# A pipelined attention block on one core, with another order of its steps and another table of PSUM banks

**Profile.** How to read it: one execution, slowest core, us unless ns; L and a number is a source line. 1 busy time by engine, 2 the same in 40 slices (tenths; PEclk the granted TensorE clock), 3 DMA queues, 4 the chain that set the end, 5 groups by cost and what they waited for, 6 DMA issues and landing times. The chain is left out here.

```text
span 548.9 us, 19802 instructions
## 1 busy us (share of the span) xinstructions
PE 531.1 (97%) x6864; PEld 436.3 (79%) x6864; DVE 430.2 (78%) x1395; ACT 418.6 (76%) x1148; POOL 304.5 (55%) x519
## 2 busy tenths in 40 slices
...
DMA packets 42801, 42.16 MB, mean 77 GB/s; under 512 B 16080, under 2 KB 33488, under 8 KB 42704
## 3 DMA queue, kind: packets, MB, share of 16 engines
...
## 5 line engine op out<-in xcount | busy, mean ns | idle before, releaser
L906 ACT ACTIVATE pr<-sm,nb 128x257 f32<-128x257 f32 x256 | 129.4, 508 | 16.2 <-DVE nb L1151 15.6
L1151 DVE CUSTOM_DVE_ANT_0 sm<-x_ps,mbias 128x257 f32<-128x257 f32 x256 | 99.1, 416 | 20.1 <-PE x_ps L1490 20.1
L677 POOL TENSOR_TENSOR cTl<-cx,cTh 128x512 fp32r<-128x512 f32 x64 | 85.1, 1344 | 21.9 <-ACT cTh L795 21.8
L795 ACT ACTIVATE pt<-x_ps 128x512 f32<-128x512 f32 x112 | 66.3, 595 | 12.3 <-PE x_ps L1500 11.9
L1500 PE MATMUL x_ps<-tab,pr 128*128 128x128 f32 x512 | 73.7, 276 | 0.0
L1500 PEld LDWEIGHTS x_ps<-tab,pr 128*128 128x128 f32 x512 | 59.1, 141 | 9.7 <-issue 0.6
L683 POOL TENSOR_SCALAR rv<-mv 128x1 f32<-128x1 f32 x32 | 7.4, 231 | 103.0 <-DVE mv L1012 91.5
L685 POOL TENSOR_TENSOR sr<-sv,halfneg 128x20 f32<-128x20 f32 x16 | 56.7, 3543 | 1.3
L1370 PE MATMUL x_ps<-wvTh,cTh 128*128 128x256 f32 x256 | 57.2, 305 | 0.0
L795 ACT ACTIVATE vv<-x_ps 128x512 f32<-128x512 f32 x64 | 37.9, 592 | 21.1 <-PE o_ps L1515 13.2
L1370 PE MATMUL x_ps<-wvTh,cTl 128*128 128x256 f32 x256 | 51.8, 284 | 0.0
...
## 6 DMA issues: line engine op xcount, KB each, us to landing
...
```

The lines of the kernel that those rows point to most:

```text
L677: g.tensor_tensor(cT[1][:, :, b % BT, :], cx[:, b % BT, :, :], cT[0][:, :, b % BT, :].bitcast(F32), ALU.subtract).then_inc(A_ctl, 1)
L795: return sc.activation(dst, src, ACT.Copy)
L906: sc.activation(pr[:, b % 2, gr, :], sm[:, b % 2, gr, :], ACT.Exp, bias=nb[:, n:n + 1], scale=-1.0, accum_out=st[:, 0, b, gr:gr + 1]).then ...
L1151: v.tensor_tensor_reduce(out=sm[:, b % 2, gr, :], in0=xb(f"S{b}", gr)[:, 0:LK], in1=mbias[:, b, :], scale=1.0, scalar=0.1 * NEG, op0=ALU.a ...
```

**Timings so far.**

- time, median of 3 (lowest to highest): 547.88 us (547.51 to 549.05)
- span of the profiled execution: 548.9 us
- TensorE (PE) busy: 531.1 us, 97%
- VectorE (DVE) busy: 430.2 us, 78%
- ScalarE (ACT) busy: 418.6 us, 76%
- GpSimd (POOL) busy: 304.5 us, 55%
- mean granted TensorE clock: 0.994

**Computes.**

```python
x = x + _L0_xattn_ref(_layernorm(x), ctx_2048, mask_BxS2_bk0, norm_w, wq, wk, wv, wo, wg)
x = x + _L0_attn_ref(_layernorm(x), w_qkv, w_proj, q_gain)
x = x + _L0_ffn_ref(_layernorm(x), w1, w2, w3)

# cross-attention
x = rmsnorm(hidden_states, norm_w)
attn = softmax(where(mask, (x @ wq.T) (memory @ wk.T)^T * HD ** -0.5, -inf))
return sigmoid(x @ wg.T) * ((attn @ (memory @ wv.T)) @ wo.T)
# self-attention: q and k are rms-normed per head and rotated, q times q_gain
attn = softmax(causal(q k^T / sqrt(16)))
return ternary_linear(rms_norm(attn @ v), w_proj)
# feed-forward: bitlinear rounds its input by its row's largest value, and its weight to -1, 0, 1
h = silu(bitlinear(x, w1)) * bitlinear(x, w3)
return bitlinear(h, w2)
```

**Patch.** The lists of steps of all five queues are replaced. The set of operations stays, and so do all instructions but the spare products. The repeated list now reaches into the steps before and after (a leading -1 or 1 is an offset to i). The first list runs to step 6 and the repeated one from there to step 13, where it was 3 and 14; the first list holds steps 4 and 5 in the same order as the repeated one. `BANK` gives other banks, and the uses of the last step (`E_z2`, `E_y`, `E_hT`) have entries of their own. `SPARE` has 250 products where it had 249: in step 16 67 for 87, in step 17 84 for 83, in step 18 99 for 79. The diff, cut to the banks, TensorE's repeated list, VectorE's last steps and the constants:

```diff
@@ -58,14 +58,14 @@
 
 
 BANK = {
-    "V1": (6,), "V2": (3,), "V3": (2,), "V4": (1,), "B_O": (0,), "B_oT": (3,), "B_wo": (5,), "B_xT": (5,),
-    "B_qkv": (5,), "D_QT": (1,), "D_kT": (3,), "D_S": (1,), "D_PV": (4,), "D_yT": (3,), "D_pj": (1,), "C_xT":
-    (6,), "C_z0": (6,), "C_z1": (2,), "C_z2": (6,), "C_hT": (4,), "C_y": (4,), "GATE": (6,), "Q_h": (5,), "Q_q":
-    (0,), "PT00": (3,), "PT01": (4,), "PT10": (4,), "PT11": (0,), "PT20": (4,), "PT21": (6,), "PT30": (5,),
-    "PT31": (6,), "FS0": (0,), "TT0": (2,), "TT1": (0,), "TT2": (6,), "TT3": (6,), "FS1": (1,), "FS2": (0,),
-    "B_st": (5,), "S0": (3, 4, 2, 0,), "S1": (3, 4, 5, 2,), "S2": (0, 2, 5, 1,), "S3": (4, 0, 3, 1,), "P_h": (0,),
-    "P_q": (1,), "P_k0": (2,), "P_k1": (3,), "P_v": (4,), "P_vx": (5,), "K00": (1,), "K10": (1,), "K20": (5,),
-    "K01": (5,), "K11": (0,), "K21": (3,), "P_kx": (6,),
+    "V1": (6,), "V2": (3,), "V3": (2,), "V4": (1,), "B_O": (0,), "B_oT": (5,), "B_wo": (2,), "B_xT": (5,),
+    "B_qkv": (5,), "D_QT": (4,), "D_kT": (3,), "D_S": (1,), "D_PV": (3,), "D_yT": (1,), "D_pj": (1,), "C_xT": (6,),
+    "C_z0": (6,), "C_z1": (2,), "C_z2": (6,), "C_hT": (0,), "C_y": (3,), "GATE": (6,), "Q_h": (5,), "Q_q": (6,),
+    "PT00": (3,), "PT01": (4,), "PT10": (4,), "PT11": (0,), "PT20": (4,), "PT21": (3,), "PT30": (5,), "PT31": (6,),
+    "FS0": (2,), "TT0": (4,), "TT1": (1,), "TT2": (6,), "TT3": (6,), "FS1": (3,), "FS2": (3,), "B_st": (5,),
+    "S0": (4, 3, 2, 0), "S1": (3, 4, 5, 2), "S2": (5, 0, 2, 1), "S3": (3, 4, 0, 1), "P_h": (0,), "P_q": (1,),
+    "P_k0": (2,), "P_k1": (3,), "P_v": (4,), "P_vx": (5,), "K00": (0,), "K10": (1,), "K20": (5,), "K01": (5,),
+    "K11": (0,), "K21": (0,), "P_kx": (6,), "E_z2": (1,), "E_y": (4,), "E_hT": (3,),
 }
 
 
@@ -75,7 +75,7 @@
 
 
 def at_end(i, use):
-    return {"C_z2": "B_qkv", "C_y": "D_QT", "C_hT": "B_O"}.get(use, use) if i == END else use
+    return {"C_z2": "E_z2", "C_y": "E_y", "C_hT": "E_hT"}.get(use, use) if i == END else use
 
 
 def use_of(step):
@@ -90,238 +90,347 @@
...
     "pe": {
...
         "each": [
-            ("S", 0), ("B_st",), ("C_xT",), ("D_QT",), ("D_kT",), ("V", 1), ("D_S",), ("S", 1), ("B_O",),
-            ("C_z", 0), ("K", 1, 0), ("B_oT",), ("K", 1, 1), ("PT", 0, 0), ("B_wo",), ("PT", 0, 1), ("V", 2),
-            ("S", 2), ("PV", 0), ("PT", 1, 0), ("PT", 1, 1), ("GATE",), ("B_xT",), ("C_z", 1), ("S", 3), ("B_qkv",),
-            ("C_z", 2), ("PV", 1), ("D_PV",), ("Q_h",), ("V", 3), ("PT", 2, 0), ("D_yT",), ("K", 2, 0),
-            ("PT", 2, 1), ("Q_q",), ("C_hT",), ("D_pj",), ("PV", 2), ("C_y",), ("K", 2, 1), ("PT", 3, 0),
-            ("PT", 3, 1), ("V", 4), ("PV", 3),
+            (-1, "PT", 3, 1), (-1, "PV", 2), ("S", 0), (-1, "V", 4), ("C_xT",), ("B_st",), (-1, "PV", 3), ("D_QT",),
+            ("D_kT",), ("V", 1), ("D_S",), ("B_O",), ("S", 1), ("C_z", 0), ("K", 1, 0), ("B_oT",), ("PT", 0, 0),
+            ("PT", 0, 1), ("B_wo",), ("K", 1, 1), ("V", 2), ("S", 2), ("PV", 0), ("PT", 1, 0), ("B_xT",),
+            ("PT", 1, 1), ("GATE",), ("C_z", 1), ("B_qkv",), ("S", 3), ("C_z", 2), ("PV", 1), ("D_PV",), ("Q_h",),
+            ("V", 3), ("K", 2, 0), ("D_yT",), ("PT", 2, 0), ("PT", 2, 1), ("C_hT",), ("Q_q",), ("D_pj",), ("C_y",),
+            ("K", 2, 1), ("PT", 3, 0),
         ],
...
     "dve": {
...
         "last": [
...
-            (15, "C_q", 2), (15, "PT", 2, 1), (15, "D_yT"), (15, "B_qkv"), (15, "C_y"), (16, "B_den"), (16, "B_o1"),
-            (16, "B_comb"), (15, "D_pj"), (16, "B_comb2"), (15, "D_xstats"), (16, "B_O"), (16, "D_scale"),
-            (16, "B_fin"), (15, "D_xq", 0), (15, "D_xq", 1), (16, "D_kT"), (15, "D_xq", 2), (16, "B_wo"),
-            (16, "B_x1"), (16, "D_S"), (16, "D_mx"), (16, "B_norm"), (16, "C_z", 0), (16, "D_s3"), (16, "C_h", 0),
-            (16, "B_xT"), (16, "C_z", 1), (16, "D_dn"), (16, "C_h", 1), (16, "D_p3"), (16, "C_z", 2), (16, "D_p4"),
-            (16, "C_h", 2), (16, "B_qkv"), (16, "B_rope"), (16, "C_q", 0), (16, "C_q", 1), (16, "C_q", 2),
-            (16, "D_yT"), (16, "C_y"), (16, "D_pj"), (17, "D_scale"), (16, "D_xstats"), (17, "D_kT"),
-            (16, "D_xq", 0), (16, "D_xq", 1), (16, "D_xq", 2), (17, "D_S"), (17, "D_mx"), (17, "D_s3"),
-            (17, "C_z", 0), (17, "C_h", 0), (17, "D_dn"), (17, "C_z", 1), (17, "D_p3"), (17, "C_h", 1),
-            (17, "C_z", 2), (17, "C_h", 2), (17, "C_q", 0), (17, "D_p4"), (17, "C_q", 1), (17, "C_q", 2),
-            (17, "D_yT"), (17, "C_y"), (17, "D_pj"), (17, "D_xstats"), (17, "D_xq", 0), (17, "D_xq", 1),
-            (17, "D_xq", 2), (18, "C_z", 0), (18, "C_h", 0), (18, "C_z", 1), (18, "C_h", 1), (18, "C_z", 2),
-            (18, "C_h", 2), (18, "C_q", 0), (18, "C_q", 1), (18, "C_q", 2), (18, "C_y"),
...
+            (15, "C_y"), (16, "B_den"), (16, "B_comb"), (16, "B_o1"), (15, "D_pj"), (16, "B_comb2"),
+            (15, "D_xstats"), (16, "B_O"), (16, "D_scale"), (16, "B_fin"), (15, "D_xq", 0), (15, "D_xq", 1),
+            (16, "D_kT"), (16, "B_wo"), (15, "D_xq", 2), (16, "B_x1"), (16, "D_S"), (16, "B_norm"), (16, "D_mx"),
+            (16, "C_z", 0), (16, "D_s3"), (16, "C_h", 0), (16, "B_xT"), (16, "C_z", 1), (16, "D_dn"), (16, "C_h", 1),
+            (16, "D_p3"), (16, "C_z", 2), (16, "D_p4"), (16, "C_h", 2), (16, "B_qkv"), (16, "C_q", 0),
+            (16, "C_q", 1), (16, "C_q", 2), (16, "D_yT"), (16, "B_rope"), (17, "D_scale"), (16, "C_y"), (16, "D_pj"),
+            (16, "D_xstats"), (17, "D_kT"), (16, "D_xq", 0), (16, "D_xq", 1), (16, "D_xq", 2), (17, "D_S"),
+            (17, "D_mx"), (17, "D_s3"), (17, "C_z", 0), (17, "C_h", 0), (17, "D_dn"), (17, "C_z", 1), (17, "C_h", 1),
+            (17, "D_p3"), (17, "C_z", 2), (17, "D_p4"), (17, "C_h", 2), (17, "C_q", 0), (17, "C_q", 1),
+            (17, "C_q", 2), (17, "D_yT"), (17, "C_y"), (17, "D_pj"), (17, "D_xstats"), (17, "D_xq", 0),
+            (17, "D_xq", 1), (17, "D_xq", 2), (18, "C_z", 0), (18, "C_h", 0), (18, "C_z", 1), (18, "C_h", 1),
+            (18, "C_z", 2), (18, "C_h", 2), (18, "C_q", 0), (18, "C_q", 1), (18, "C_q", 2), (18, "C_y"),
...
-FIRST, LAST = 3, TILES - 2
+FIRST, LAST = 6, 13
 
 
 
 EARLY = 25
 SPARE = {
-    (16, "D_QT", 0): 8, (16, "D_kT", 0): 5, (16, "D_S", 0): 2, (16, "C_z", 0): 5, (16, "B_xT", 0): 7,
-    (16, "C_z", 2): 8, (16, "D_PV", 0): 18, (16, "D_yT", 0): 5, (16, "C_hT", 0): 25, (16, "D_pj", 0): 1,
-    (16, "C_y", 0): 3, (17, "D_kT", 0): 12, (17, "D_S", 0): 7, (17, "C_xT", 0): 6, (17, "C_z", 0): 5,
-    (17, "C_z", 2): 11, (17, "D_PV", 0): 32, (17, "D_yT", 0): 5, (17, "C_hT", 0): 2, (17, "D_pj", 0): 3,
-    (18, "C_xT", 0): 30, (18, "C_z", 0): 5, (18, "C_z", 2): 9, (18, "C_hT", 0): 30, (18, "C_y", 0): 5,
+    (16, "B_oT", 0): 4, (16, "D_S", 0): 2, (16, "C_z", 0): 5, (16, "B_xT", 0): 4, (16, "B_qkv", 0): 13,
+    (16, "D_PV", 0): 14, (16, "D_yT", 0): 3, (16, "C_hT", 0): 18, (16, "C_y", 0): 4, (17, "D_kT", 0): 6,
+    (17, "D_S", 0): 9, (17, "C_xT", 0): 7, (17, "C_z", 0): 5, (17, "C_z", 2): 12, (17, "D_PV", 0): 23,
+    (17, "D_yT", 0): 3, (17, "C_hT", 0): 15, (17, "C_y", 0): 4, (18, "C_xT", 0): 41, (18, "C_z", 0): 5,
+    (18, "C_hT", 0): 51, (18, "C_y", 0): 2,
 }
 
 
 def at_each(eng, i):
 
-    return [(i, step) for step in SCHEDULE[eng]["each"]]
+    return [(i + step[0], step[1:]) if isinstance(step[0], int) else (i, step) for step in SCHEDULE[eng]["each"]]
 
 
 def listed(eng, part):
```

More of the change, by code:

```diff
@@ L92 @@
         "first": [
[10 rows of a table removed]
[L103 to L107, removed]
@@ new lines @@
+            (3, "K", 2, 0), (3, "D_yT"), (3, "PT", 2, 0), (3, "PT", 2, 1), (3, "C_hT"), (3, "Q_q"), (3, "D_pj"),
+            (3, "C_y"), (3, "K", 2, 1), (3, "PT", 3, 0), (3, "PT", 3, 1), (3, "PV", 2), (4, "S", 0), (3, "V", 4),
+            (4, "C_xT"), (4, "B_st"), (3, "PV", 3), (4, "D_QT"), (4, "D_kT"), (4, "V", 1), (4, "D_S"), (4, "B_O"),
+            (4, "S", 1), (4, "C_z", 0), (4, "K", 1, 0), (4, "B_oT"), (4, "PT", 0, 0), (4, "PT", 0, 1), (4, "B_wo"),
+            (4, "K", 1, 1), (4, "V", 2), (4, "S", 2), (4, "PV", 0), (4, "PT", 1, 0), (4, "B_xT"), (4, "PT", 1, 1),
@@ new lines @@
+            (4, "GATE"), (4, "C_z", 1), (4, "B_qkv"), (4, "S", 3), (4, "C_z", 2), (4, "PV", 1), (4, "D_PV"),
[3 rows of a table added]
+            (5, "D_S"), (5, "B_O"), (5, "S", 1), (5, "C_z", 0), (5, "K", 1, 0), (5, "B_oT"), (5, "PT", 0, 0),
+            (5, "PT", 0, 1), (5, "B_wo"), (5, "K", 1, 1), (5, "V", 2), (5, "S", 2), (5, "PV", 0), (5, "PT", 1, 0),
+            (5, "B_xT"), (5, "PT", 1, 1), (5, "GATE"), (5, "C_z", 1), (5, "B_qkv"), (5, "S", 3), (5, "C_z", 2),
+            (5, "PV", 1), (5, "D_PV"), (5, "Q_h"), (5, "V", 3), (5, "K", 2, 0), (5, "D_yT"), (5, "PT", 2, 0),
@@ L134 @@
[L134 to L137, removed]
+            (12, "PT", 3, 1), (12, "PV", 2), (13, "S", 0), (12, "V", 4), (13, "C_xT"), (13, "B_st"), (12, "PV", 3),
@@ new lines @@
+            (13, "D_QT"), (13, "D_kT"), (13, "V", 1), (13, "D_S"), (13, "B_O"), (13, "S", 1), (13, "C_z", 0),
```

(115 more changed lines are left out.)

179 lines of the change are left out of this document (100 added, 79 removed), and 96 rows, old and new, of the table SCHEDULE.

**Outcome.** The edit cost 1.8% of the run time.

The changed kernel took 558.9 us (median of 4 runs, 556.58 to 560.3) where the kernel before, run beside it, took 548.46 us (547.51 to 549.23). The ratio is 1.0185, with a 95% interval of 1.0149 to 1.0221: 1.85% slower. The profiled execution took 559.61 us; its span is 557.8 us.

What follows compares the result with a forecast made beforehand. TensorE was taken to bound the middle, with gains left at the edges: 547.9 - 1.0 (fill) - 2.0 - 0.3 + 0.5 (drain), about 545.1 us; 545.3 us was taken, with a range of 541.5 to 548.8 us.

Steps and rivals of the forecast that it cites:

- a better fill: Fill, 20 to 40 us: TensorE idle 2.2 us; an order suiting loads and copies better may give back about 1 us.
- an unchanged middle: Stretch 100 to 140 us: TensorE busy 39.84 of 40 us, so no order can take out more than a few tenths.
- a shorter drain: Last tile's chain through VectorE sets the end: 2.0 us and 0.3 us gained, C_hT about 0.5 us later.
- The strongest way to a slower time: Twelve middle tiles: quarter-microsecond waits, 3 us in all; unimproved fill and drain, 551 us; slower by over 0.3%: chance 0.14.
- B_rope's wait for the root on GpSimd: Drain, step 16: C_q and D_yT, about 2 us of VectorE work, fill B_rope's wait for the 3.5 us root; gain 2 us.
- The earlier transpose in step 17: Drain: D_p4 issued about 1 us earlier, but low half of yT follows the same VectorE work; gain 0.3 us at most.
- The 51 spares of step 18: Drain: 51 spares ahead of C_hT where there were 30; C_hT may start about 0.5 us later.

**Why the prediction was wrong.**

The prediction gave 545.3 us, 541.5 to 548.8 us, as a sum of a better fill (-1.0 us), an unchanged middle, and a shorter drain (-2.0, -0.3 and +0.5 us). Measured were 558.9 us against 548.46 us. The main cause is two collisions that the new orders make. In the fill a load of context stands in the load queue behind a load that waits 8.6 us for VectorE, and TensorE stands still for 4.39 us for want of it. In eleven middle tiles a subtraction on GpSimd overlaps VectorE's work; the subtraction xn there took 1.37 us in ten of them, and 0.35 us once the overlap was gone, and a read that TensorE waits for comes late by as much. With one load step and one ScalarE step moved, and all the rest of the change kept, the kernel took 546.4 us, 0.56% under the kernel before (ratio 0.9944, 0.9907 to 0.998) and 12.3 us under the changed kernel on the same chip.

**The fill: forecast -1 us, measured +6.6 us up to the end of the third tile (tile 2).** This is the step that failed by most. The estimate was read from the old idle time alone (2.2 us between 20 and 40 us), as if a new order could only give some of it back; the new load order was not followed. In it the context of item 2 of the second tile stands behind a load of x, and that load waits 8.6 us for VectorE. Two weights of 704 KB come ahead of it as well. ScalarE's list has the cast of that context ahead of the copy that frees bank 4, so ScalarE stood 4.92 us and TensorE 4.39 us, and after the wait TensorE's granted clock was at its lower level (1.2 GHz) for 3.41 us, some 1.7 us of work. With that one load moved ahead, the kernel took 551.33 us (ratio to the kernel before 1.0022, for 1.0185); with only the weights moved behind it, 551.61 us. So ScalarE's list and the new bank cost nothing at that place once the context is in time. About half of the 6.6 us is idle time of TensorE (7.1 us for 3.9 us between 20 and 100 us, from the windows) and about half the two new stretches of half clock (3.4 us of work). The second of them, at 76 us, follows a wait of 1.9 us for GpSimd, which no run took away. The forecast gain did not come even with the load moved ahead: TensorE was then idle 4.6 us between 20 and 100 us, for 3.9 us in the kernel before.

The Trainium skill says of this, in TensorE: Matmul & The Clock Gate, What's actually happening, that the throttled state is the default and that activity releases it. The traces agree: the four profiles with a wait of 4.4 us to 5.1 us there show a half clock that begins during it or at its end (at 41.6 us to 45.4 us), and the three with the load or the weights moved show none between 20 us and 67 us. Shorter waits did so only at times: a wait of 1.9 to 2.8 us for GpSimd, between 65 us and 76 us in all seven profiles of the changed kernel and its variants, was followed by a stretch of half clock in five of them.

**The middle: forecast no change, measured +3.6 us over ten tiles.** The prediction said that no order can take more than a few tenths of a microsecond out of 40 us there, since TensorE was busy 99.6%. That holds for gains; the step that failed is that the sum then carried the middle at zero, with nothing for a loss. The strongest way to a slower time was named as a new wait of a quarter of a microsecond a tile through order and banks. Such a wait came (0.38 us before B_xT, TensorE's transpose of xn; the tile 0.3 us longer), but it was given too small a chance. GpSimd's subtraction `cTl` of 1.28 us, which starts when ScalarE's cast CT 5 is done, now overlaps VectorE's xn = x - mean: xn took 1371 ns in the median (436 ns before), and 348 ns once CT 5 was moved behind two steps. The new list of VectorE also has xn ahead of the read of the bank that TensorE needs next, so that this read is late by the same microsecond. With the cast's move alone the kernel took 553.13 us and a middle tile 30.4 us; with B_xT moved back in TensorE's order instead, it took 574.17 us and a tile 32.2 us, because the next step waits for the next bank of the same reader. The new banks alone therefore do not make the loss. That the old banks, or xn in its old place on VectorE, would have hidden the long xn is possible; no run tried it.

The Trainium skill, in SBUF — State Buffer, Who interferes with whom, states that GpSimd shares a pair of SBUF ports with VectorE, that `tensor_scalar` in a 2-port mode and instructions with two SBUF inputs contend for it, and that the one which comes second is blocked for the whole of the other. The trace agrees to within 0.2 us: `cTl` starts at 180.67 us beside a VectorE instruction with two SBUF inputs, lasts 1.73 us for its usual 1.28 us, and `xn`, started at 181.18 us, ends 0.15 us after it. In the one tile of the eleven (at 335 us) where `cTl` came 0.03 us ahead of that VectorE instruction, it kept its 1.27 us, the other took 1.80 us for 0.68 us, and `xn` behind it took 0.34 us.

**The drain: forecast -1.8 us in all, measured -1.7 us from the end of the last product of the probabilities with V, for another reason.** That the two numbers meet is luck, and no run took the drain's moves apart; what follows is read from the traces before and after. I took the 2.8 us in which VectorE stood idle for B_rope's wait for the root on GpSimd. B_rope doesn't wait for it; the step D_scale does. What the move did was take the products of B_rope, 1.6 us, out from ahead of the feed-forward's maximum and put them into the 2.1 us in which VectorE waits for the products of C_y. From the end of that last product with V to the maximum it is 14.6 us for 16.0 us before. The earlier transpose in step 17 brought the low half of yT 0.4 us nearer (12.3 us for 12.7 us behind `kbd`, the keys' product with a table in step 17; up to 0.3 us was forecast), and from there to x it took 0.3 us longer, most likely for the spares there (15 ahead of C_hT for 2, 4 ahead of C_y for none, none ahead of D_pj for 3); no run took them away. The 51 spares of step 18 made C_hT 0.3 us later, where I had put in 0.5 us, but cost nothing at the end: from x to the last output it is 13.4 us both times.

**The range** left out what both losses are: an instruction or a wait at a new place that holds up an engine in its order. It also left out the slower case that the prediction itself named, which ended at 551 us. A change of all lists at once needs a wider upper side.
